# A recurrent loop with 250 steps written out instead of 50

## The diff under test

HALF goes from 25 to 125 steps, and BODY with it from 50 to 250, so the loop has 25 passes. An input product covers HALF columns, so it grows from 25 to 125 columns; the number of them in each step, `PER = ceil(48 / HALF)`, falls from 2 to 1, and the last 77 steps of a half have none. The buffers of the states h, h1 and h2 grow from 50 to 250 steps, and the copy on GpSimd from 25 to 125. The activation table is loaded by an instruction of its own ahead of ScalarE's loop.

```diff
--- before.py
+++ after.py
@@ -1801,7 +1801,7 @@
             hop_transform(nc, k, hop, X, H, agg, table, WnT, WsT, bn, bs)
 
 
-HALF = 25
+HALF = 125
 BODY = 2 * HALF
 assert N % BODY == 0
 FP16_TOP = 14
@@ -2032,6 +2032,7 @@
                 def _(act):
                     back = act.alloc_register("unscale")
                     act.reg_load(back, sc[0:1, 1:2])
+                    nc.scalar.preload_act_table(ACT.Sigmoid)
                     with act.Fori(0, N // BODY) as i:
                         for s in range(BODY):
                             hf, col, t = s // HALF, s % HALF * KD, i * BODY + s
```

## The computation

```python
def step(carry, xs):          # 6250 times, batch of 1, 256 wide
    h, c = carry
    xi_t, xf_t, xg_t, xo_t = xs          # x @ U + b, one row of each
    i_t = jax.nn.sigmoid(xi_t + h @ V_i)
    g_t = jnp.tanh(xg_t + h @ V_c)
    o_t = jax.nn.sigmoid(xo_t + h @ V_o)
    c_new = h * c + i_t * g_t
    h_new = o_t * jnp.tanh(c_new)
    return ((h_new, c_new), h_new)
```

## The kernel as it stood

| what | value |
|---|---|
| median of 3 executions | 21944.94 us |
| lowest and highest | 21944.29 and 21952.03 us |
| span of the profiled execution | 21945.0 us |
| PE busy | 14346.5 us, 65% |
| DVE busy | 11129.5 us, 51% |
| ACT busy | 7575.7 us, 35% |
| POOL busy | 6072.3 us, 28% |
| granted PE clock from 15000 to 21400 us | 0.50 of full speed |
| DMA traffic in the same stretch | 4 GB/s |
| ACT table loads on line 2040 | 125, 1283 ns each |

### Profiler output for the unedited kernel

The page is one execution under the profiler, slowest core; times in us unless marked ns, Lnnn a source line. Parts: engine busy times, 40 slices in busy tenths (PEclk is TensorE's granted clock), DMA queues, the critical chain, the costliest instruction groups (busy, mean ns, idle before and its releaser), DMA issues. The chain is left out here.

```text
span 21945.0 us, 718236 instructions
## 1 busy us (share of the span) xinstructions
PE 14346.5 (65%) x259448; PEld 11105.6 (51%) x259449; DVE 11129.5 (51%) x57848; ACT 7575.7 (35%) x56505; POOL 6072.3 (28%) x6737
## 2 busy tenths in 40 slices
PE   5417878714864565656777777777777777777776
PEld 3212246512543444444566666666666666666665
DVE  6416666631125545454555555555555555555555
ACT  0007841100110020100455555555555555555554
POOL 1676666675526747476000000000000000000000
PEclk9558977757986777777555555555555555555555
DMA  0000012301013333333000000000000000000000
GB/s 29 15 5 5 1 48 82 74 14 44 24 41 103 102 76 102 75 103 86 6 4 4 4 4 4 4 4 4 4 4 4 4 4 4 4 4 4 4 4 15
DMA packets 344758, 617.89 MB, mean 28 GB/s; under 512 B 152419, under 2 KB 222154, under 8 KB 340328
## 3 DMA queue, kind: packets, MB, share of 16 engines
q0 software_dynamic: 251520, 473.04, 8.5%
q1 hardware_dynamic: 89704, 98.43, 1.4%
HBM read 506.71 MB, written 64.29 MB: 26 GB/s over the span
## 5 line engine op out<-in xcount | busy, mean ns | idle before, releaser
L2024 PE MATMUL lr_Z<-ls_h,ls_V 128*128 128x1 f16 x225000 | 7186.5, 166 | 3316.4 <-DVE ls_h L2071 2623.7
L2024 PEld LDWEIGHTS lr_Z<-ls_h,ls_V 128*128 128x128 f16 x225000 | 6667.9, 105 | 4152.9 <-DVE ls_h L2071 3442.9
L2065 DVE SCALAR_TENSOR_TENSOR ls_c<-ls_S,ls_hc 128x1 f32<-128x1 f32 x12500 | 2374.0, 220 | 4116.6 <-ACT ls_S L2041 4116.6
L2040 ACT ACTIVATE ls_S<-lr_Z 128x1 f32<-128x1 f32 x12500 | 2070.6, 171 | 5260.5 <-PE lr_Z L2024 5260.5
L1985 POOL COPY ls_HT<-ls_h 128x50 f32 x250 | 56.3, 225 | 11233.4 <-DVE ls_h L2073 11233.4
L620 PE MATMUL prop_sum<-prop_G,prop_S 128*128 128x256 f32 x5040 | 1894.5, 555 | 1676.1 <-DMA prop_G<-hop_table,prop_idx 1276.1
L607 POOL DMA_INDIRECT prop_G<-hop_table,prop_idx x2520 | 2386.5, 947 | 1355.1 <-issue 804.5
L620 PEld LDWEIGHTS prop_sum<-prop_G,prop_S 128*128 128x128 f32 x5040 | 1426.1, 290 | 2144.4 <-issue 991.3
L2071 DVE TENSOR_TENSOR ls_h<-ls_S,ls_th 128x1 f16<-128x1 f32 x12500 | 1879.9, 163 | 817.4 <-ACT ls_th L2048 49.4
L2048 ACT ACTIVATE ls_th<-ls_c 128x1 f32<-128x1 f32 x12500 | 2098.4, 199 | 0.0
L2045 ACT ACTIVATE ls_S<-lr_Z 128x1 f32<-128x1 f32 x12500 | 2068.7, 171 | 0.0
(11 more groups left out here) (407 smaller groups left out, 15623.5 us busy)
## 6 DMA issues: line engine op xcount, KB each, us to landing
prop_G<-hop_table,prop_idx POOLq DMA_INDIRECT x2520
hop_table<-gnn_H SPq DMA_DIRECT2D x3, 6400.0 KB, 20.3
me_W<-in_L_ffn_W SPq DMA_DIRECT2D x16, 1024.0 KB, 10.9
moe_out<-me_Ys SPq DMA_DIRECT2D x108, 128.0 KB, 1.7
gm_AG<-gat_atable,gm_idx POOLq DMA_INDIRECT x840
gs_G<-gat_table,gs_idx POOLq DMA_INDIRECT x840
sd_records<-sc_ring_recsd,sc_ring_placesd POOLq DMA_INDIRECT x784, 2.1
ss_records<-me_ring_recss,me_ring_placess POOLq DMA_INDIRECT x432, 2.1
```

What stands on the lines that cost most here:

```text
L2024: mm = nc.tensor.matmul(Z[hf][bank][:, col:col + 1], (V2 if part == "21" else V1)[:, q, ROWS.index(row), :], hx[:, prev, q:q + 1], start=F ...
L2040: nc.scalar.activation(S[:, s % 2, m:m + 1], Z[hf][m][:, col:col + 1], ACT.Sigmoid, scale=back)
L2065: nc.vector.scalar_tensor_tensor(c[:, e, m:m + 1], S[:, e, KD + m:KD + m + 1], S[:, e, m:m + 1], hc[:, m:m + 1], ALU.mult, ALU.add).then_i ...
```

## Expected

The prediction took the recurrent loop as bound by a chain through TensorE, ScalarE and VectorE, plus a seam at each pass. 21945 - 515 (seams) + 4 (wider products ahead) gives 21434 us, 8 in 10 between 21395 and 21480.

## On the chip

Faster: a run takes 2.3% less time than it did.

The changed kernel takes 21435.49 us (median of 4 runs, 21427.66 to 21445.01) where the kernel before takes 21944.61 us (median of 4 runs, 21940.15 to 21952.03). The ratio is 0.9769, with a 95% interval of 0.9755 to 0.9782: 509 us less. The profiled execution after has a span of 21425.9 us.

A forecast was written before the change was run, and what follows sets the result against it.

The forecast's parts named there:

- One hundred seams at 5.15 us each: Between passes of the recurrent loop: 100 fewer seams of 5.15 us each take away 515 us.
- The table load taken out of the pass is worth nothing: At a seam: ScalarE's load ends at 15029.27, TensorE is held until 15031.20, so hoisting the load gives nothing.
- The rival that was feared: Hand-placed load lacks one function; each step reloads the 1.28 us table: 8000 us more, 29434 us; slower given 0.04.
- Straight code of 250 steps runs without an issue wait: Inside a pass: 50 steps already run with no issue wait, so 250 should too; no row shows longer code.
- The 48 input products ahead of the loop: Ahead of the recurrent loop: these products, made wider, cost about 4 us more, an estimate.
- Inside the loop they stayed hidden: Input products grow from 25 to 125 columns, one a step, and stay hidden in the gap before the next state.
- The steady step stays at 1.70 us: In the recurrent loop away from seams: the chain through the engines stays at 1.70 us a step.

## Afterwards

### Why the prediction was right, and where its terms were off

The forecast was 21434 us (21395 to 21480) and the kernel took 21435.49. The main cause of the measured 509 us is that the recurrent loop has 25 passes where it had 125, and that TensorE stands still at each seam of two passes: 5.14 us each before, 637 us in 124 seams, against 130 us in 24 seams after. With 250 steps written out on TensorE, ScalarE and VectorE and nothing else of the change, the same 100 seams went and with them the whole gain: ratio 0.9758, seams of 5.42 us.

- *One hundred seams at 5.15 us each, read from the half passes and from two issue waits of TensorE.* This held. With the longer pass alone, input products and table load left as they were, the ratio was 0.9758 (0.9741 to 0.9774), which is the whole change's 0.9769. The seams of the changed kernel were not exactly 5.15 but 5.41 us, so the sum of all seams fell by 507.0 us and not by 515, 8 us less than forecast. Traces of kernels with unchanged code of TensorE gave seams from 5.14 to 5.30 us, so part of this is how runs differ.
- *The table load taken out of the pass is worth nothing, as it ends before TensorE's sums are made.* This held in this kernel: with the load hoisted alone the ratio was 1.0001 (0.9992 to 1.0011), and ScalarE waited for TensorE instead. The reason is an order of three stops. With 250 steps a pass on TensorE alone, a seam took 3.11 us, set by ScalarE's wait of 2.47 us and its load of 1.28; with the load hoisted too it took 2.45 us, and VectorE was last. With the longer pass on ScalarE and VectorE alone nothing was gained, ratio 0.9996 (0.9987 to 1.0006). The rival that was feared, a hand-placed load that brings the wrong set so that each step loads again, did not come: ScalarE has 56381 instructions after and had 56505, 124 fewer, which is one load for 125. The page "ScalarE: Activation LUTs" of the Trainium skill, under "What ACT_TABLE_LOAD costs", gives about 1283 ns for the instruction; the trace has 1283 ns for each of the 125.
- *Straight code of 250 steps runs without an issue wait.* This held: in 47 halves of the changed kernel (11000 to 21000 us) TensorE waited for issue 48 times, twice for each seam and nowhere else.
- *The 48 input products ahead of the loop, five times as wide, cost about 4 us.* This term was mis-sized, and no row stood behind it: the stage took 3.23 us before (10606.33 to 10609.56) and 11.12 us after (10596.82 to 10607.94), so 7.9 us, or 1.6 ns for each added column of a product. Inside the loop they stayed hidden, as forecast; TensorE's idle time behind one fell from 0.44 to 0.23 us.
- *The steady step stays at 1.70 us.* Nearly so, but a term was left out. Halves of 42.551 us for 25 steps and 212.542 us for 125 solve to 1.6999 us a step and 0.053 us once in each half. In the first step of a half VectorE's write of the state starts late. The timeline of before has the last step of a half and the first of the next:

```profile
15073.02 0.30 DVE L2071 TENSOR_TENSOR ls_h<-ls_S,ls_th 128x1 f16<-128x1 f32 x2
...
15074.80 0.23 DVE L2071 TENSOR_TENSOR ls_h<-ls_S,ls_th 128x1 f16<-128x1 f32 x2 [0.20 <-ACT ls_th L2048]
```

VectorE is idle for 0.20 us ahead of this write in the first step of every half (43.9 us in 222 halves before, 9.3 us in 47 after), and for 0.13 us in the other steps. There are 200 halves fewer: 10.7 us gained. With longer passes but halves of 25 steps this gain was not there, a half still took 42.55 us. The program has one more semaphore wait of VectorE at this place, for GpSimd's copies, but the copy itself is not what holds it: that semaphore starts at 2, so a half needs only the copy of the half before last, and even the latest copy (15073.56, 0.23 us long) was over 1 us before the write at 15074.80. That the extra wait instruction costs the time is argued; no run took it away alone.

So the error of 1.5 us is luck: 8 us of gain too much and 3.9 us of cost too little stood against 10.7 us of gain that was not foreseen. It is also smaller than what executions differ by: those of the changed kernel spread over 17 us, and the two profiled ones already differ by 9.5 us where the stage of the loop begins.

That the stop is for code was only read off the word issue in the forecast. The traces bear it out. The DMA view of before, first from 15025 to 15035 us, over a seam:

```profile
DMA packets 7, 0.08 MB, mean 8 GB/s; under 512 B 0, under 2 KB 0, under 8 KB 0
...
q8 instruction: 3, 0.05, 2.2%
q14 instruction: 4, 0.03, 1.0%
```

and from 15000 to 15010 us, inside a pass:

```profile
DMA packets 3, 0.04 MB, mean 4 GB/s; under 512 B 0, under 2 KB 0, under 8 KB 0
...
q8 instruction: 2, 0.03, 1.4%
q14 instruction: 1, 0.01, 0.3%
```

All packets are instructions, and there are 7 over the seam and 3 without one. Which engine a queue serves shows when passes are made longer on some engines alone. The pages of two such kernels, first with 250 steps a pass on TensorE alone, then on ScalarE and VectorE alone, where the kernel before has 2133 and 1401:

```profile
q8 instruction: 1934, 31.69, 0.6%
q14 instruction: 1401, 11.48, 0.2%
```

```profile
q8 instruction: 2132, 34.93, 0.7%
q14 instruction: 1025, 8.40, 0.1%
```

A hundred seams fewer on TensorE take 199 packets from the first queue and none from the second; on ScalarE and VectorE they take 376 from the second and 1 from the first. With the longer pass on all three engines 200 and 376 went. The whole change took 275 from the first; the other 75 go with the 9600 input products that it saves. And in each of the 124 seams of before, one packet of the first queue comes ahead of TensorE's first restart and one between its two restarts, each of them landed 1.2 to 1.8 us before TensorE goes on. When 64 instructions were put ahead of TensorE's loop, the second of its two waits, 2.71 us after 17 products, went away, and both packets came ahead of the one restart that was left; a seam took 4.07 us. The page "Runtime: NRT & Kernel Launch" of the Trainium skill, under "Instruction fetch mechanics", says that code is streamed ahead in 16 KiB blocks and that a taken branch to outside the blocks at hand forces a fetch before execution can go on. The packets of the first queue agree with the size (30.44 MB in 1858, 16.4 KB each); those of the second are half of it (8.40 MB in 1025, 8.2 KB each), and no run shows whether two of them make a block there. The second wait, at a fixed place in the code, agrees with a block's end just behind the loop's head.

### What to carry to other kernels

In this loop each engine stops for its own code at the loop's end, and as the chain goes through all engines the longest stop counts in full at each pass, 5.14 us here: compare a stretch with a loop end and one without, and multiply by the passes before anything else. Unroll for the engine with the longest stop first. A cost that another engine's stop covers is worth nothing until that stop is gone, and then only as much as the next in the row allows: of the table load's 1.28 us, 0 and then 0.66. Where an engine's code lies counts too: 64 instructions put ahead of TensorE's loop took over a microsecond off each pass.

### What the runs showed that was not expected

- A seam of the same loop took 5.14 to 5.30 us with 17 products between two waits, and 4.07 us with TensorE's code moved by 64 instructions, where the first wait grew by 1.4 us as the second one of 2.7 us went. Both packets of code stood ahead of TensorE's restart in every one of its 124 seams.
- The three engines' stops are of similar length taken one by one: 2.98 us for TensorE's first wait, 2.47 us for ScalarE, 2.88 us for VectorE, with the 0.45, 0.82 and 0.56 us in them for which each is idle at that place of a normal step. TensorE held up the chain the longest as it stopped twice.
- TensorE's granted clock was 0.50 of full speed, 1.2 GHz, in the loop of both kernels (15000 to 21400 us before, 15000 to 21000 us after), in which a single-column product and its weight load take 0.03 us start to start (36 in 1.15 us); fewer seams did not change the mean of 166 ns for one.
